# Block maxima over two PSUM banks at once, a split combine, and logits moved by one step and one bank

## The edit

The s and c banks become one tile of two banks. The scores of a pair are reduced by one VectorE instruction over both banks in pieces of 64 keys, into a small tile of partial maxima; after the pairs 7 and 15 five small reductions join them into the rows that are turned. TensorE waits for these joins before it turns the maxima. The logits move from pair 12 and the u bank to pair 13 and the g bank. In the softmax stage the second products 13 and 14 come in group 0 and 15 in group 1 (before: one in each of the groups 0, 1 and 2), and the combine is issued in two pieces, in the groups 2 and 4 (before: both in 4). The split of the maxima subtracts straight into its second bfloat16 part. The three projections are issued as four quarters each. The restack of q moves to the next softmax stage, the placing of the first maxima ahead of the restack of t, and one attention step from pair 1 to pair 0. The diff is whole, but for the declaration of two counters.

```diff
 
 
 CHUNKS = [[(0, 0)], [(1, 0), (2, 192), (7, 384)], [(3, 0), (4, 192)], [(5, 0), (6, 192)]]
-REDUCES = [[(0, 0, 1, 512)], [(1, 0, 2, 192), (7, 384, 1, 128)], [(3, 0, 2, 192)], [(5, 0, 2, 192)]]
 
 
 CHUNK_PIECES = [[((0, 0, 192, 0), (1, 0, 192, 0)), ((0, 192, 192, 192), (2, 0, 192, 192)),
...
 
 
 LAG = 3
-ATTEND_AT = {0: (0, 1, 2), 1: (3, 4, 5), 2: (6, 7)}
+ATTEND_AT = {0: (0, 1, 2, 3), 1: (4, 5), 2: (6, 7)}
 TURN_O0, TURN_O1, VALUES, TURN_BACK, OUT = 1, 3, 4, 5, 6
 STATS, NORM = 0, 2
 TURN_XN, PROJ_T, PROJ_Q, PROJ_K = 7, 8, 9, 10
-MAX0, LOGITS = 11, 12
+MAX0, LOGITS = 11, 13
+
+SECONDS_AT = {0: (13, 14), 1: (15,)}
 
 
 
 S, C, U, G = range(4)
 PLACE = {"o0": U, "o1": G, "values": U, "back": G, "out": U, "xn": G, "t": U, "q": G, "k": U, "max0": G,
-         "logits": U, "max1": S, "att0": U, "att1": G, "comb": C, "gates0": S, "gates1": C}
+         "logits": G, "max1": S, "att0": U, "att1": G, "comb": C, "gates0": S, "gates1": C}
 
 
 def place(use):
...
     if use in PLACE:
         return PLACE[use]
     kind, n = use
-    return {"ch": (S, C), "sec": (U, G)}[kind][n % 2]
+    return {"ch": (S, S), "sec": (U, G)}[kind][n % 2]
 
 
 def uses_of_gelu(with_out, early):
...
         beside.update({TURN_XN: "xn", PROJ_T: "t", PROJ_Q: "q", PROJ_K: "k", LOGITS: "logits"})
     order = ["att1"] if with_out else []
     for i in range(PAIRS):
-        order += [("ch", 2 * i), ("ch", 2 * i + 1)]
+        order.append(("ch", i))
         if i in beside:
             order.append(beside[i])
         if i >= LAG:
...
 
 
         mx = [[sb(f"mx{h}{x}", [P, MXR]) for x in range(2)] for h in range(2)]
+
+        part_max = sb("part_max", [P, 4, 28])
         m_tmp = sb("m_tmp", [MXR, P])
         m_parts = sb("m_parts", [MXR, 2, 3, P], BF16)
         combT = sb("combT", [P, N])
...
         y = sb("y", [P, NT, D])
 
         ring = ps("ring", [P, 2, 2, N])
-        u_bank, g_bank, s_bank, c_bank = (ps(n, [P, N]) for n in ("u_bank", "g_bank", "s_bank", "c_bank"))
+        u_bank, g_bank = (ps(n, [P, N]) for n in ("u_bank", "g_bank"))
+        chunks = ps("chunks", [P, 2, N])
+        s_bank, c_bank = chunks[:, 0, :], chunks[:, 1, :]
 
         first_in, w1raw_in, rows_in, const_in = (sem(n) for n in ("first_in", "w1raw_in", "rows_in", "const_in"))
         made = sem("made")
+        mx_ready = sem("mx_ready")
         w1_split = sem("w1_split")
         w1_in = sem("w1_in")
         x_in, xr_in = sem("x_in"), sem("xr_in")
...
                 uses.phase(uses_of_softmax(more))
                 place_max(1, p)
                 if more:
+                    restack_q(1 - p)
                     restack_k(1 - p)
                 load_y(b)
                 if more:
...
                     sp.wait_ge(xn_ready, xn_s.up(NT))
                     if early2:
                         load_x(b + 2)
+                place_max(0, p)
                 if early:
                     wait(sp, ring_full, ring_s.now)
                     restack_t(1 - p)
-                place_max(0, p)
-                if early:
-                    restack_q(1 - p)
                 ring_s.up(GROUPS + 2 * NG)
 
             def prologue():
...
 
             def gate_exp(logits_free):
 
-                act.wait_ge(u_free, logits_free)
+                act.wait_ge(g_free, logits_free)
                 nc.scalar.activation(pz[:, :], z[:, :], ACT.Exp).then_inc(pz_ready, 1)
 
             def take_q():
...
 
             def take_logits():
 
-                dve.wait_ge(u_full, uses.full("logits"))
-                zp = u_bank[:, :].rearrange("p (r e) -> p r e", r=R)
+                dve.wait_ge(g_full, uses.full("logits"))
+                zp = g_bank[:, :].rearrange("p (r e) -> p r e", r=R)
                 link(nc.vector.tensor_reduce(per_head(0, False), zp, AX.X, ALU.max))
-                nc.vector.tensor_tensor(by_expert(z), zp, per_head(0), ALU.subtract).then_inc(u_free, 1)
+                nc.vector.tensor_tensor(by_expert(z), zp, per_head(0), ALU.subtract).then_inc(g_free, 1)
 
             def keep_first(one, n):
 
...
                             bias.unsqueeze(1).broadcast_to([HALF, ms.stop - ms.start, NG, AD]), ALU.add)
                 ins.then_inc(u_free, 1)
 
-            def take_max(k):
-                g, c = k // 4, k % 4
-                dve.wait_ge(full[k % 2], uses.full(("ch", k)))
-                for i, col, n, width in REDUCES[c]:
-                    at = g % 4 * NBK + i
-                    ins = nc.vector.tensor_reduce(mx[g // 4][k % 2][:, at:at + n],
-                                                  banks[k % 2][:, col:col + n * width].rearrange("p (n w) -> p n w", n=n),
-                                                  AX.X, ALU.max)
-                ins.then_inc(free[k % 2], 1)
+            def take_max(i):
+                g = i // 2
+                dve.wait_ge(s_full, uses.full(("ch", i)))
+                n, to = ((8, 0), (6, 16))[i % 2]
+                src = chunks[:, :, 0:n * BZ].rearrange("p a (n w) -> p a n w", w=BZ)
+                nc.vector.tensor_reduce(
+                    part_max[:, g % 4, to:to + 2 * n].rearrange("p (a n) -> p a n", a=2), src, AX.X,
+                    ALU.max).then_inc(s_free, 1)
+
+            def join_max(h):
+                dve.wait_ge(s_free, uses.full(("ch", 8 * h + 7)))
+                out = [mx[h][x][:, :].rearrange("p (g i) -> p g i", g=4) for x in range(2)]
+                nc.vector.tensor_reduce(out[0][:, :, 0], part_max[:, :, 0:8], AX.X, ALU.max)
+                for x, i, at, n, w in ((0, 3, 16, 2, 3), (1, 1, 8, 2, 3), (1, 5, 22, 2, 3), (1, 7, 14, 1, 2)):
+                    src = part_max[:, :, at:at + n * w].rearrange("p g (n w) -> p g n w", n=n)
+                    ins = nc.vector.tensor_reduce(out[x][:, :, i:i + n], src, AX.X, ALU.max)
+                ins.then_inc(mx_ready, 1)
+                dve.wait_ge(mx_ready, mx_s.up())
 
             def take_mT(h):
                 at = place(f"max{h}")
...
                 wait(dve, m_in[h], m_in_s.now)
                 src, parts = banks[at][0:MXR, 0:P], m_parts[:, h, :, :]
                 link(nc.vector.tensor_copy(parts[:, 0, :], src))
-                link(nc.vector.tensor_tensor(m_tmp[:, :], src, parts[:, 0, :], ALU.subtract))
-                nc.vector.tensor_copy(parts[:, 1, :], m_tmp[:, :]).then_inc(free[at], 1)
+                nc.vector.tensor_tensor(parts[:, 1, :], src, parts[:, 0, :], ALU.subtract)
+                nc.vector.tensor_tensor(m_tmp[:, :], src, parts[:, 0, :], ALU.subtract).then_inc(free[at], 1)
                 dve.wait_ge(free[at], uses.full(f"max{h}"))
                 nc.vector.tensor_tensor(parts[:, 2, :], m_tmp[:, :], parts[:, 1, :], ALU.subtract).then_inc(m_split, 1)
                 dve.wait_ge(m_split, m_s.up())
...
                 m_in_s.up(16 * 6)
                 gate_half(PAIRS - 3)
                 if more:
-                    dve.wait_ge(u_free, z_made)
+                    dve.wait_ge(g_free, z_made)
                     route_first()
                 gate_half(PAIRS - 2)
                 if more:
...
                 gates_s.up(32)
                 uses.phase(uses_of_gelu(with_out, early))
                 for i in range(PAIRS):
-                    take_max(2 * i)
-                    take_max(2 * i + 1)
+                    take_max(i)
+                    if i % 8 == 7:
+                        join_max(i // 8)
                     if with_out and i == TURN_O0:
                         normalise_o(0)
                     if with_out and i == TURN_O1:
...
                     for ab, ms in ((half, slice(0, STRAIGHT)), (1 - half, slice(STRAIGHT, NBK))):
                         nc.vector.memset(v_dg[rows, ms, :, 16 * ab + AD:16 * ab + AD + 1], 1.0).then_inc(made, 1)
                 take_logits()
-                dve.wait_ge(u_free, uses.full("logits"))
+                dve.wait_ge(g_free, uses.full("logits"))
                 dve.wait_ge(rows_in, 16)
                 route_first()
                 route_second()
...
         def _(pe):
             mm = nc.tensor.matmul
 
-            xn_s, gate_s, hid_s, prob_s, added_s, t_in_s, q_in_s, k_in_s, m_in_s = (Count() for _ in range(9))
+            xn_s, gate_s, hid_s, prob_s, added_s, t_in_s, q_in_s, k_in_s, m_in_s, mx_s = (Count() for _ in range(10))
             uses = Uses()
 
             def claim(use):
...
                 at = place(use)
                 pe.wait_ge(g_free, uses.full("xn"))
                 claim(use)
-                mm(banks[at][:, :], weight[:, :], xnT[:, :], start=True, stop=True).then_inc(full[at], 1)
+                for q in range(4):
+                    cols = slice(32 * q, 32 * (q + 1))
+                    ins = mm(banks[at][cols, :], weight[:, cols], xnT[:, :], start=True, stop=True)
+                ins.then_inc(full[at], 1)
 
             def logits():
                 pe.wait_ge(u_free, uses.full("t"))
                 claim("logits")
                 for j in range(NT):
```

(44 more changed lines are left out.)

## What the kernel has to compute

```python
# attention: 16 heads of 8; 8 blocks of 64 queries
att0 = einsum('bhqd,bhkd->bhqk', qb[:, :, 0], k) * scale          # block 0 sees all keys
out0 = einsum('bhqk,bhkd->bhqd', softmax(att0), v)
# block i > 0 sees the blocks i, i-1 and i+1
att  = einsum('bhnqd,bhnwkd->bhnqwk', qb[:, :, 1:], kw) * scale
outw = einsum('bhnqwk,bhnwkd->bhnqd', softmax over (w, k), vw)
attention = concat(out0, outw) @ Wo + bo

# experts: every token split into 8 heads of 16, 16 experts, the best 2 kept
t = (xn @ Wm + bm).reshape(-1, 16)
w = softmax(t @ expert_emb);  topw, topi = top_k(w, 2)
hmid = gelu(einsum('td,edi->tei', t, W1) + b1)                     # all 16 experts
eo = einsum('tei,eio->teo', hmid, W2) + b2
experts = (eo[topi] * topw).sum(1).reshape(...) @ Wo + bo
```

## Where the time went without the edit

| | before |
|---|---|
| median of 3 runs | 1167.74 us (1167.57 to 1172.51) |
| profiled execution: time, span | 1167.34 us, 1165.2 us |
| TensorE (PE) busy | 1021.5 us, 88% |
| VectorE (DVE) busy | 904.0 us, 78% |
| ScalarE (ACT) busy | 796.0 us, 68% |
| GpSimd (POOL) busy | 457.1 us, 39% |
| granted TensorE clock, mean | 0.964 |
| chain that ended last | PE 63%, DVE 19%, ACT 14%, issue 2% |

### One profiled run, no edit

The page is one execution under the profiler, slowest core; times in us unless marked ns, Lnnn a source line. Parts: engine busy times, 40 slices in busy tenths (PEclk is TensorE's granted clock), DMA queues, the critical chain, the costliest instruction groups (busy, mean ns, idle before and its releaser), DMA issues.

```text
span 1165.2 us, 41157 instructions
## 1 busy us (share of the span) xinstructions
PE 1021.5 (88%) x17952; PEld 493.6 (42%) x17952; DVE 904.0 (78%) x1760; ACT 796.0 (68%) x882; POOL 457.1 (39%) x411
## 2 busy tenths in 40 slices
PE   2498989889898998989899898998989899898996
PEld 1134435354443544435354443534435344443534
DVE  8788797787788778787777788877787787788771
ACT  0368676676867668676675867667666675867683
POOL 4454251624426253351624426262351624416121
PEclk9699999999999999999999999999989999999999
DMA  1763747456284554647456274653637456274530
GB/s 58 144 126 84 149 96 134 89 107 124 69 161 81 118 102 98 140 82 134 89 107 124 71 161 85 124 110 81 137 81 145 79 111 120 69 155 77 107 72 21
DMA packets 114172, 122.96 MB, mean 106 GB/s; under 512 B 19053, under 2 KB 80877, under 8 KB 113886
## 3 DMA queue, kind: packets, MB, share of 16 engines
q1 hardware_dynamic: 113994, 120.33, 51.6%
HBM read 10.24 MB, written 4.19 MB: 12 GB/s over the span
## 4 chain that ended last, share of the span: by engine, by line
PE 63%; DVE 19%; ACT 14%; issue 2%; SPq 1%; POOL 0%; DMA 0%; ACTq 0%; DVEq 0%
PE ring L906 15%; ACT arena L535 10%; PE u_bank L918 9%; PE g_bank L918 8%; DVE mx L682 7%; PE s_bank L884 5%; PE g_bank L957 4%; PE ring L941 4%; PE c_bank L928 4%; PE u_bank L957 3%; PE u_bank L845 3%; DVE gated L705 3%; DVE v_dg L672 2%; ACT L535 2%; DVE xn L607 2%
## 5 line engine op out<-in xcount | busy, mean ns | idle before, releaser
L550 ACT ACTIVATE arena<-ring 128x1024 f32<-128x1024 f32 x512 | 498.0, 1021 | 281.1 <-PE ring L906 281.0
L456 POOL TENSOR_TENSOR gated<-gated 128x512 f32<-128x512 f32 x128 | 174.6, 1364 | 498.0 <-DVE gated L705 496.8
L906 PE MATMUL ring<-t_st,w_st 99*32 99x512 bf16 x4096 | 282.3, 388 | 0.0
L535 ACT ACTIVATE arena<-ring 128x1024 f32<-128x1024 f32 (+1 forms) x256 | 216.8, 927 | 43.8 <-PE ring L941 43.6
L682 DVE TENSOR_REDUCE mx<-s_bank 128x1 f32<-128x512 f32 (+1 forms) x256 | 159.5, 623 | 74.2 <-PE s_bank L884 71.4
L906 PEld LDWEIGHTS ring<-t_st,w_st 99*32 99x32 bf16 x4096 | 115.5, 98 | 195.0 <-issue 102.8
L682 DVE TENSOR_REDUCE mx<-c_bank 128x2 f32<-128x384 f32 (+1 forms) x384 | 165.6, 459 | 0.0
L941 PE MATMUL ring<-q_st,k_st 64*64 64x64 bf16 (+2 forms) x4096 | 100.0, 216 | 52.1 <-ACT arena L535 46.6
L918 PE MATMUL g_bank<-arena,weights 128*32 128x512 f32 x1024 | 143.3, 633 | 0.0
L918 PE MATMUL u_bank<-arena,weights 128*32 128x512 f32 x1024 | 137.4, 604 | 0.0
L705 DVE SCALAR_TENSOR_TENSOR gated<-u_bank,first,gated 128x512 f32<-128x512 f32 x128 | 96.0, 750 | 39.0 <-PE u_bank L918 35.4
(11 more groups left out here) (115 smaller groups left out, 1303.2 us busy)
## 6 DMA issues: line engine op xcount, KB each, us to landing
gated<-gates SPq DMA_DIRECT2D x256, 256.0 KB, 5.4
t_st<-t_parts SPq DMA_DIRECT2D x96, 128.0 KB, 4.6
q_st<-q_parts SPq DMA_DIRECT2D x96, 128.0 KB
k_st<-k_parts SPq DMA_DIRECT2D x96, 128.0 KB, 2.6
xt<-in_x SPq DMA_DIRECT2D x16, 256.0 KB, 5.1
y<-in_x SPq DMA_DIRECT2D x16, 256.0 KB, 3.2
out<-y SPq DMA_DIRECT2D x16, 256.0 KB, 5.6
q_st<-m_parts SPq DMA_DIRECT2D x192, 4.0 KB, 2.2
```

The source lines that it names most:

```text
L456: nc.gpsimd.tensor_tensor(gated[:, 2 * j, :], gated[:, 2 * j, :], gated[:, 2 * j + 1, :], ALU.add).then_inc(halves_added, 1)
L535: nc.scalar.activation(prob_half[g // 4][:, g % 4, at:at + UNIT_WIDTH[n]], src, ACT.Exp).then_inc(prob_ready, 1)
L550: nc.scalar.activation(hid[:, gi % G_RING, :, :], ring[:, gi % 2, :, :], ACT.Gelu).then_inc(hid_ready, 1)
L906: ins = mm(ring[32 * q:32 * (q + 1), gi % 2, a, :], w1_st[:, t * P + 32 * q:t * P + 32 * (q + 1)], t_st[p][:, h, :], start=True, stop=True)
```

## Measured

The kernel now needs 5.3% less time.

The changed kernel takes 1106.39 us (median of four runs, 1105.66 to 1111.72) against 1170.12 us for the kernel before in the same job (1167.57 to 1172.92): a ratio of 0.9465, with a 95% interval of 0.9423 to 0.9506. The forecast was 1135 us, with 1115 as the lower end. The direction was right and the gain about twice the one forecast.

The account below looks back on a forecast made before the run. TensorE was taken as the bound, waiting for VectorE's gating and for ScalarE. Terms of 15, 15 and 5 us made 35 us off 1167.7, less some for ScalarE's limit: 1135 us, between 1115 and 1156.

Parts of the forecast that it names:

- the logits' new place: Before the logits: one pair later and in the g bank, about 1.0 of 1.8 us a batch saved, about 15 us.
- the split combine: Softmax stage: the first eight combine matmuls move earlier, about 1.0 us a batch leaves the chain, 15 us.
- the merged maxima: VectorE's reductions of the scores: VectorE gains 2.4 us a batch, perhaps 0.3 us reaches TensorE, 5 us.
- one hop: Split of the first maxima, ahead of VectorE's gating: loses one operation, counted beside the logits' saving without its own size.
- The stronger case for a slower kernel: Join and earlier second product hold up gating chain and ScalarE, 1.2 us more a batch than saved: 1187 us; slower 0.07.

## Looking back

### Why the prediction was wrong: a waiting operation read as work, and no term for the clock

The forecast was 1135 us, from three terms of 35 us in all: 15 for the logits' new place, 15 for the split combine and 5 for the merged maxima. The gain measured is 64 us, from 1170.1 to 1106.4 us. The main cause is the smallest edit of the diff, the split of the maxima whose second part is now subtracted straight out of PSUM: alone in the kernel before it gives 1139.6 instead of 1170.6 us, and undone in the changed kernel it costs 32 us (1138.5 us), about half of the gain either way. It gives twice, as a shorter batch and as a TensorE clock that falls less often. Two steps of the forecast failed with it: the shorter split stood in the term of the logits as "one hop", with no price of its own, and half clock stood in no term.

**Which parts carry a batch.** A batch, from one softmax stage to the next, lasts 67.88 us before and 65.24 us after where TensorE's clock never fell. A stretch of half clock is one in which the granted clock stood at 0.5, so 1.2 instead of 2.4 GHz. Each part undone by itself in the changed kernel:

| undone | batch | stretches of half clock | time |
|---|---|---|---|
| nothing (the changed kernel) | 65.24 us | 4 | 1106.4 us |
| the shorter split | 66.47 us (+1.23) | 12, one of double length | 1138.5 us |
| the quartered projections | 65.83 us (+0.59) | 9 | 1121.4 us |
| the merged maxima | 65.76 us (+0.52) | 8 | 1120.2 us |
| the logits' new place | 65.66 us (+0.42) | 6 | 1117.1 us |
| the split combine | 65.26 us (+0.02) | 3 | 1107.9 us |

The five differences add up to 2.78 us, against 2.64 us in all. The move of an attention step and the order of the restacks were not run alone.

**The wait before the logits was the right place, but the wrong edit was credited.** The forecast gave the logits' move about 1.0 us a batch and the split "one hop". The wait did go (26.8 to 0.4 us), but the move alone, in the kernel before, brought only 0.29 us a batch: the wait before the scores of the next pair grew from 8.4 to 25.8 us. That kernel took 1145.7 us all the same, 25 us less, because eleven stretches of half clock went, which the forecast did not have: the move gained time, but not by the shorter wait it was credited with. With the logits put back alone the changed kernel took 1117.1 us, 0.42 us a batch and two stretches more. What TensorE waits for here is VectorE's chain. In the kernel before it is (timeline, start, us, engine):

```profile
562.91 1.05 POOL L426 TENSOR_TENSOR q_parts<-q,zero_col 128x512 bf16<-128x512 f32 x1
563.14 0.28 DVE L693 TENSOR_TENSOR m_tmp<-g_bank,m_parts 32x128 f32<-32x128 f32 x1
563.45 0.58 DVE L694 CAST m_parts<-m_tmp 32x128 bf16<-32x128 f32 x1
564.03 1.16 POOL L427 TENSOR_TENSOR qk_tmp<-q,q_parts 128x512 f32<-128x512 f32 x1
564.07 1.27 DVE L696 TENSOR_TENSOR m_parts<-m_tmp,m_parts 32x128 bf16<-32x128 f32 x1
```

The last operation has 128 elements a partition and takes 0.28 us in 17 of its 32 times; here it starts 0.04 us after a GpSimd operation starts and ends 0.15 us after that one ends. The forecast quoted its 1.28 us without asking what made it so long. The copy before it is drawn out too, to 0.58 us, and ends 0.07 us after the GpSimd operation before. In the last batch, with no split of q on GpSimd beside them, the same two take 0.21 and 0.28 us and the whole chain 1.14 us:

```profile
1122.28 0.28 DVE L696 TENSOR_TENSOR m_parts<-m_tmp,m_parts 32x128 bf16<-32x128 f32 x1
```

The changed kernel has no operation there that reads SBUF alone but the last one:

```profile
603.81 1.04 POOL L431 TENSOR_TENSOR q_parts<-q,zero_col 128x512 bf16<-128x512 f32 x1
603.99 0.28 DVE L707 TENSOR_TENSOR m_parts<-g_bank,m_parts 32x128 bf16<-32x128 f32 x1
```

The last one still ends 0.15 us after a GpSimd operation, but it starts late in it, at 604.50, and takes 0.50 us. The chain takes 1.31 us (603.69 to 605.00) instead of 2.50 (562.84 to 565.34), and 2.54 us again where the longer split is put back in the changed kernel: 1.2 us, as much as the 1.23 us of the table.

**The combine: half clock was read as a wait, and one half moved away shortens nothing.** The forecast took the 3.31 us of one combine for 2.0 us of work and 1.3 us of waiting for GpSimd, and expected 1.0 us a batch from moving one half away. The granted clock stood at 0.5 for nearly all of that stretch (0.50 from 588 to 590 us); in other batches the same sixteen matmuls take 1.88 us. And moving half of them shortens nothing: TensorE then waits for GpSimd's last addition, itself at the end of VectorE's routing of the next batch, 12.0 us in 15 times. With the combine in one piece again the batch is 65.26 us, against 65.24.

**The maxima: the single reductions were sized rightly, VectorE's gain was not.** The reductions take 1222 and 955 ns, as estimated. But the forecast added up the old ones one by one (1.53 us for an even pair), and in the trace they overlap: the next one starts 0.08 us before the last one ends. All reductions of the maxima occupy VectorE for 303.5 us before and, joins included, 297.7 us after. With the old reductions put back alone VectorE is busy for 875.9 instead of 870.4 us, 0.34 us a batch where the forecast had 2.4. Of these it let 0.3 us through to TensorE; put back they cost 0.52 us a batch, at three waits of TensorE for VectorE. So that term came out near its size for a wrong reason; why more arrives than VectorE gains is open.

**The projections had no term in the sum.** Four 32-column matmuls in place of one of 128 columns save 0.06 us themselves, and the four-column-group product behind them takes 0.86 instead of 0.99 us. Three times a batch that is 0.57 us by the rows, and 0.59 us when undone.

**The clock had no term either, and is a third of the gain.** A stretch of half clock makes its batch 1.5 to 1.8 us longer. There were 17 before and are 4 after: 13 x 1.6 = 21 us, beside 15 x 2.64 = 40 us of shorter batches. That the clock by itself is worth this much was shown in the kernel before: with 24 matmuls of no use in the wait before the logits, its batch stays at 67.90 us, the stretches fall from 17 to 2 and the time from 1170.6 to 1146.7 us. The page's mean clock of 0.964 said it ahead: 0.036 of lost rate, if it is all half clock, is 0.072 x 1165 = 84 us at half rate, of which the start of the kernel accounts for 20. But the mean is not a price by itself. From 30 to 60 us the granted clock is 0.72 in the changed kernel and 1.00 with the maxima put back, and the first softmax stage begins at 90.8 and 91.0 us; runs of the changed kernel with a mean clock of 0.991 and 0.982 took 1106.9 and 1105.7 us. Half clock at the start costs nothing that these runs show. The Trainium skill, in "TensorE: Matmul & The Clock Gate", section "Terms", puts the penalty at the throttled time times the share of pulses that is held back, so at half of it; the 15 stretches that went when the wait was filled held 51 us of half clock, which would be 26 us, an estimate by that rule, and 24 us were measured. The trace agrees there, but not for the half clock at the start.

The stronger case for a slower kernel, that the joins and the earlier second product would hold up the gating, did not come: the joins occupy VectorE for 1.2 us a batch, where the forecast had 1.4, and are paid for by the shorter reductions.

What is open: which batches have a stretch of half clock. In the changed kernel all four lie at the combine, in every fourth or fifth batch; with the maxima put back they come in every second batch, and with the shorter split alone in all of the first nine and then not at all. The count follows from small shifts that these runs do not explain, so the direct shares of the table are firmer than the split of a part's total into batch and clock.

### What to carry to other kernels

An operation much longer than in its other executions can be a wait that the profile books as work, as 1.27 against 0.28 us was here: look for what ran beside it on other engines, and try an operand from another memory. Moving the waiting work to a later place can move the wait along with it, as it did here until the chain ahead got shorter. Durations of neighbours can overlap, so what an engine gains is read from its busy time and not from their sum. Before pricing matmuls from one place of a trace, read the granted clock of that place: a wait that leads to half clock costs itself and the slow stretch behind it.

### What the runs showed of the hardware

VectorE's `tensor_tensor` with both operands in SBUF (32x128) took 0.28 us alone and 1.27 us beside a GpSimd operation that had just started; with one operand in PSUM it took 0.28 us in the changed kernel while GpSimd was busy from 603.81 to 604.85 us. The Trainium skill, in "SBUF — State Buffer", section "Who interferes with whom", states that a VectorE instruction with two SBUF inputs contends with a GpSimd instruction that reads SBUF, and one with at most one does not outside the 2-port modes. The trace agrees with both halves for `tensor_tensor`. The copy, with a single SBUF input, took 0.58 us beside GpSimd and 0.21 us in the last batch; no row shows whether it ran in one of the modes that the page excepts.

In the kernel before, TensorE entered a wait of 1.8 to 2.1 us before the logits at full clock in 15 batches, and in 9 of them the granted clock fell to half at its end or up to 1.5 us behind it. It fell there in none when the wait was shortened to 0.55 us or filled with matmuls. Where the wait was cut in two, before the scores and before the logits, it fell in none of 15 batches with the logits moved alone, and in one of 15 with the longer split put back (waits of 1.21 and 0.39 us).
